# Attention: a third bank for the scores to be exponentiated, one bank for all jobs, values weighed two steps at a time

## The diff under test

The exponential's scores rotate through three banks (3, 4, 5). The values of two steps are weighed together, at every second step, in bank 6. All jobs use bank 7, in one order, and each waits until the job before has been read. Preparation jobs and their reading by ScalarE move to the middle of a step; the jobs of the other kind are spread over other steps. A fourth buffer holds exponentials and a second one holds sums.

```diff
-        PT = [PT2[:, 0], PT2[:, 1], core.GY[:, at:at + GH * QH].rearrange("p (h t) -> p h t", h=GH)]
+        PT = [PT2[:, 0], PT2[:, 1], core.GY[:, at:at + GH * QH].rearrange("p (h t) -> p h t", h=GH), sb("exp_scores", [P, GH, QH])]
+        NPT = len(PT)
...
-        SB, XB = 3, 2
+        SB, XB = 3, 3
+        VB, JB = 6, 7
...
-        B6 = {1: "o21"} | {2 + j: f"tail{j}" for j in range(TB + 1)} | {
-            9: "m1", 10: "o00", 13: "o01", 19: "o10", 21: "m2", 25: "o11", 31: "o20", 33: "m0"}
+        B6 = {2: "o21", 4: "tail0", 6: "tail1", 8: "tail2", 9: "m1", 10: "tail3", 12: "tail4", 14: "tail5", 15: "tail6",
+              16: "o00", 17: "o01", 20: "o10", 21: "m2", 26: "o11", 31: "o20", 33: "m0"}
...
         def prep_bank(j, banks):
-            return 7 if banks == 1 else 6 + j % 2
+            return JB if banks == 1 else VB + j % 2
+
+        def jobs_at(M, first, last):
+
+            found = []
+            if not last and 0 <= M - PREP_AT < JOBS:
+                found.append(M - PREP_AT)
+            if M in B6 and not (first and B6[M] in LATE) and not (last and B6[M] == "m0"):
+                found.append(B6[M])
+            return found
...
                 def weigh_values(b, M):
+                    weigh_block(b, M)
+                    weigh_block(b, M + 1)
+
+                def weigh_block(b, M):
                     g, half, j = M // MICRO, M % MICRO // TB, M % TB
                     if M % MICRO == 0:
                         pe.wait_ge(v_full, b * NG + (g + 1))
-                    pe.wait_ge(exp_set, b * (M_ALL * GH) + ((M + 1) * GH + XB))
+                    if j % 2 == 0:
+                        pe.wait_ge(exp_set, b * (M_ALL * GH) + ((M + 2) * GH + XB))
                     if j == 0:
                         pe.wait_ge(ov_set, b * (2 * NG) + (2 * g + half + 1))
                     for h in range(GH):
-                        mm = nc.tensor.matmul(ps[32 * h:32 * h + 32, 5, 0:QH], V[:, j, g * GH + h, :], PT[M % 3][:, h, :],
+                        mm = nc.tensor.matmul(ps[32 * h:32 * h + 32, VB, 0:QH], V[:, j, g * GH + h, :], PT[M % NPT][:, h, :],
                                               start=(j == 0), stop=(j == TB - 1))
                     mm.then_inc(pv_done, 1)
 
+                def job_bank_free(b, job):
+
+                    if isinstance(job, str):
+                        pe.wait_ge(b6_free, b6(b, job) + 2)
+                    elif job <= TB:
+                        pe.wait_ge(prep_free, (b + 1) * (TB + 1) + (job + 2))
+                    else:
+                        pe.wait_ge(r_set, (b + 1) * 6 + (job - TB + 1))
...
                             exp_scores(b, M, q)
                             if more:
                                 scores(mb, t, q)
-                            if q == 1 and M > 0:
-                                weigh_values(b, M - 1)
+                            if q == 1:
+                                jobs(b, M, first, last, True)
+                            if q == 1 and M > 0 and M % 2 == 0:
+                                weigh_values(b, M - 2)
                             if q == 1 and M == 0 and not first:
-                                weigh_values(b - 1, M_ALL - 1)
-                        if M in B6 and not (first and M < 2 + TB + 1) and not (last and B6[M] == "m0"):
-                            bank6_job(b, B6[M])
-                        if not last and 0 <= M - PREP_AT < JOBS:
-                            prep_job(b + 1, M - PREP_AT)
+                                weigh_values(b - 1, M_ALL - 2)
+                        jobs(b, M, first, last, False)
+
+                def jobs(b, M, first, last, prep):
+                    for job in jobs_at(M, first, last):
+                        if isinstance(job, str) == prep:
+                            continue
+                        before = job_before(M, job, first, last)
+                        if before is not None:
+                            job_bank_free(b, before)
...
+                        if prep:
+                            prep_job(b + 1, job)
+                        else:
+                            bank6_job(b, job)
...
-                            nc.scalar.activation(PT[M % 3][:, h, :], ps[:, SB + c % XB, 0:QH], ACT.Exp, scale=HD ** -0.5).then_inc(exp_set, 1)
+                            nc.scalar.activation(PT[M % NPT][:, h, :], ps[:, SB + c % XB, 0:QH], ACT.Exp, scale=HD ** -0.5).then_inc(exp_set, 1)
+                            if h == 1 and not last and 0 <= M - PREP_AT < JOBS:
+                                read_prep(b + 1, M - PREP_AT)
...
-                        if not last and 0 <= M - PREP_AT < JOBS:
-                            read_prep(b + 1, M - PREP_AT)
...
+                        if not last and TB < M - PREP_AT < JOBS:
+                            rest(b + 1, M - PREP_AT)
                         if more:
                             maxima(mb, t, 1)
...
-                        if not last and TB < M - PREP_AT < JOBS:
-                            rest(b + 1, M - PREP_AT)
```

More of the change, by code:

```diff
@@ L768, in attention_phase @@
         at += TB * D
-        PT = [PT2[:, 0], PT2[:, 1], core.GY[:, at:at + GH * QH].rearrange("p (h t) -> p h t", h=GH)]
+        PT = [PT2[:, 0], PT2[:, 1], core.GY[:, at:at + GH * QH].rearrange("p (h t) -> p h t", h=GH), sb("exp_scores", [P, GH, QH])]
+        NPT = len(PT)
         at += GH * QH
         parts = core.GY[:, at:at + 9 * S // 2].bitcast(BF16).rearrange("p (k j t) -> p k j t", k=3, j=3)
+        at += 9 * S // 2
+        ov = core.GY[:, at:at + 2 * QH].rearrange("p (u t) -> p u t", u=2)
         qkv_w = sb("qkv_w", [HALF, 2, 3 * D])
@@ L783, in attention_phase @@
         nm_parts = sb("minus_max_parts", [GH * TB, NG, 3, P], BF16)
-        ov = sb("numer_denom", [P, QH])
         rc = sb("recip_denom", [P, HB, GH])
@@ L807, in attention_phase @@
         MIDDLE = {PREP_AT + TB + 4 + 2 * t: t for t in range(3)}
-        B6 = {1: "o21"} | {2 + j: f"tail{j}" for j in range(TB + 1)} | {
-            9: "m1", 10: "o00", 13: "o01", 19: "o10", 21: "m2", 25: "o11", 31: "o20", 33: "m0"}
+        B6 = {2: "o21", 4: "tail0", 6: "tail1", 8: "tail2", 9: "m1", 10: "tail3", 12: "tail4", 14: "tail5", 15: "tail6",
+              16: "o00", 17: "o01", 20: "o10", 21: "m2", 26: "o11", 31: "o20", 33: "m0"}
+        assert len(B6) == 16 and TB == 6
         ORDER = list(B6.values())
-        LATE = TB + 2
+        LATE = ["o21"] + [f"tail{j}" for j in range(TB + 1)]
+        FIRST = [what for what in ORDER if what not in LATE]
+        STAT_AT = 18
         def b6(b, what):
@@ L819, in b6, with job_before @@
                 return 0
-            none = 1 if isinstance(b, int) and b == B else 0
-            return b * len(ORDER) + (ORDER.index(what) - LATE + 1 - none)
-        def prep_bank(j, banks):
-            return 7 if banks == 1 else 6 + j % 2
+            if isinstance(b, int) and b == 0:
+                return 1 + FIRST.index(what)
+            if isinstance(b, int) and b == B:
+                return len(FIRST) + (B - 1) * len(ORDER) + LATE.index(what)
+            return b * len(ORDER) + (1 + len(FIRST) - len(ORDER) + ORDER.index(what))
+        def prep_bank(j, banks):
+            return JB if banks == 1 else VB + j % 2
[6 more added lines that the diff above has]
+            return found
+        def job_before(M, job, first, last):
+            own = jobs_at(M, first, last)
+            if own.index(job) > 0:
+                return own[own.index(job) - 1]
+            for m in range(M - 1, -1, -1):
+                if jobs_at(m, first, last):
+                    return jobs_at(m, first, last)[-1]
+            return None
         def ahead(b, M):
@@ L919, in place_values @@
                         if before is not None:
-                            pool.wait_ge(pv_done, before * M_ALL + ((g + 1) * MICRO + 3))
+                            pool.wait_ge(pv_done, before * M_ALL + ((g + 1) * MICRO + NPT))
                         nc.gpsimd.tensor_tensor(V[:, :, hs, 0:HD], VN[:, :, g * GH * HD:(g + 1) * GH * HD].rearrange("p i (h c) -> p i h c", h=GH),
@@ L939, in prep_job @@
                     bank = prep_bank(j, banks)
[L940 to L946, removed]
+                    if banks == 2:
+                        if 0 < j <= TB + 1:
+                            pe.wait_ge(prep_free, nb * (TB + 1) + j)
+                        if j == 0:
+                            pe.wait_ge(r_set, nb * 6 + 1)
+                        if j > TB + 1:
+                            pe.wait_ge(r_set, nb * 6 + (j - TB - 1))
                     if j < TB:
@@ L991, in weigh_values @@
                     for h in range(GH):
-                        mm = nc.tensor.matmul(ps[32 * h:32 * h + 32, 5, 0:QH], V[:, j, g * GH + h, :], PT[M % 3][:, h, :],
+                        mm = nc.tensor.matmul(ps[32 * h:32 * h + 32, VB, 0:QH], V[:, j, g * GH + h, :], PT[M % NPT][:, h, :],
```

(69 more changed lines are left out.)

## The computation

```python
h = _ln(x, ln1_g, ln1_b)
qkv = (h @ qkv_w).reshape(B, S, 3, HEADS, hd).transpose(2, 0, 3, 1, 4)
q, k, v = (qkv[0], qkv[1], qkv[2])
att = jax.nn.softmax(jnp.einsum('bhqd,bhkd->bhqk', q, k) * hd ** (-0.5), axis=-1)
o = jnp.einsum('bhqk,bhkd->bhqd', att, v).transpose(0, 2, 1, 3).reshape(B, S, D)
x = x + o @ proj_w + proj_b
```

## Baseline

| | before |
|---|---|
| time, median of 3 runs | 2234.5 us (2232.51 to 2236.65) |
| span of the profiled execution | 2237.3 us |
| PE busy | 1868.0 us, 83% |
| DVE busy | 1309.1 us, 59% |
| ACT busy | 819.1 us, 37% |
| PE, DVE, ACT busy in 900 to 1100 us of the span | 190.46, 154.32, 129.95 of 200 us |

### One profiled run, no edit

The page is one execution under the profiler, slowest core; times in us unless marked ns, Lnnn a source line. Parts: engine busy times, 40 slices in busy tenths (PEclk is TensorE's granted clock), DMA queues, the critical chain, the costliest instruction groups (busy, mean ns, idle before and its releaser), DMA issues. The chain is left out here.

```text
span 2237.3 us, 40415 instructions
## 1 busy us (share of the span) xinstructions
PE 1868.0 (83%) x11148; PEld 1160.1 (52%) x11149; DVE 1309.1 (59%) x3394; ACT 819.1 (37%) x1814; POOL 353.3 (16%) x328
## 2 busy tenths in 40 slices
PE   4997987569999999999999996443299999999990
PEld 3776876314343434353535332432177777777770
DVE  4675349367877787777777881655233333333335
ACT  0442112117666666666666764221011111111110
POOL 1000111311010101010100010565311111111120
PEclk7998998559999999999999998555599999999995
DMA  3003840051322131313030300344111111111107
GB/s 106 1 0 102 243 123 0 11 96 40 58 47 52 39 58 37 61 34 64 27 70 22 70 7 3 92 127 123 56 36 36 35 39 35 35 39 36 35 26 255
DMA packets 121833, 132.95 MB, mean 59 GB/s; under 512 B 16029, under 2 KB 115753, under 8 KB 121722
## 3 DMA queue, kind: packets, MB, share of 16 engines
q1 hardware_dynamic: 100746, 102.29, 19.3%
q0 software_dynamic: 9984, 20.51, 2.7%
q10 hardware_dynamic: 10992, 9.01, 1.3%
HBM read 90.86 MB, written 40.46 MB: 59 GB/s over the span
## 5 line engine op out<-in xcount | busy, mean ns | idle before, releaser
L1140 DVE TENSOR_REDUCE half_max<-ps 128x1 f32<-128x384 f32 x1152 | 574.0, 551 | 149.2 <-PE ps L972 128.5
L972 PE MATMUL ps<-short_then_w 96*128 96x384 bf16 x1152 | 391.4, 342 | 28.3 <-DMA short_then_w<-qk_parts 18.2
L981 PE MATMUL ps<-short_then_w 99*128 99x384 bf16 x1152 | 385.6, 337 | 33.5 <-ACT short_then_w L1095 15.5
L1095 ACT ACTIVATE short_then_w<-ps 128x384 f32<-128x384 f32 x768 | 336.3, 490 | 123.0 <-PE ps L981 101.2
L981 PEld LDWEIGHTS ps<-short_then_w 99*128 99x128 bf16 x1152 | 110.8, 97 | 353.5 <-ACT short_then_w L1095 205.6
L1633 PE MATMUL ps<-short_then_w,x_hT 96*128 (+1 forms) x832 | 289.0, 489 | 0.4 <-issue 0.4
L1664 ACT ACTIVATE hidden<-ps 128x768 f32<-128x768 f32 x104 | 84.3, 811 | 480.2 <-PE ps L1633 480.2
L1685 DVE COPY hiddenT<-ps 128x768 f32<-128x768 f32 x104 | 99.6, 958 | 232.6 <-PE ps L1640 232.5
L1649 PE MATMUL ps<-gate_then_w,hiddenT 128*128 x1248 | 220.3, 326 | 0.9 <-DVE slot_out L1693 0.8
L1649 PEld LDWEIGHTS ps<-gate_then_w,hiddenT 128*128 128x128 f32 x1248 | 200.4, 190 | 1.4 <-issue 1.4
L1633 PEld LDWEIGHTS ps<-short_then_w,x_hT 96*128 96x128 f32 (+1 forms) x832 | 150.9, 191 | 85.5 <-issue 2.6
(11 more groups left out here) (196 smaller groups left out, 2387.7 us busy)
## 6 DMA issues: line engine op xcount, KB each, us to landing
short_then_w<-qk_parts SPq DMA_DIRECT2D x288, 96.0 KB, 3.8
toeplitz<-filt_rows SPq DMA_DIRECT2D x48, 512.0 KB, 5.3
qk_parts<-gate_then_w SPq DMA_DIRECT2D x24, 576.0 KB, 3.0
slot_rows<-slot_x SPq DMA_DIRECT2D x104, 96.5 KB, 1.9
expert_rows<-tok_y SPq DMA_DIRECT2D x16, 576.0 KB, 10.1
short_then_w<-in_w SPq DMA_DIRECT2D x8, 576.0 KB
gate_then_w<-in_w SPq DMA_DIRECT2D x8, 576.0 KB
out_dram<-h_resid ACTq DMA_DIRECT2D x8, 576.0 KB, 7.7
```

Source lines behind the costliest of these rows:

```text
L972: nc.tensor.matmul(ps[:, k % SB, 0:QH], QS[0:SPLIT, g * GH + h, i * P:(i + 1) * P], KS[0:SPLIT, g * GH + h, half * QH:(half + 1) * QH], st ...
L981: nc.tensor.matmul(ps[:, SB + c % XB, 0:QH], KS[:, g * GH + h, j * P:(j + 1) * P], QS[:, g * GH + h, half * QH:(half + 1) * QH], start=Tru ...
L1095: nc.scalar.activation(PT[M % 3][:, h, :], ps[:, SB + c % XB, 0:QH], ACT.Exp, scale=HD ** -0.5).then_inc(exp_set, 1)
L1140: nc.vector.tensor_reduce(mx[:, g, k // 2, k % 2:k % 2 + 1], ps[:, k % SB, 0:QH], AX.X, ALU.max).then_inc(mx_set, 1)
```

## On the chip

| | before | changed |
|---|---|---|
| time, median of 4 | 2233.51 us (2230.98 to 2236.65) | 2255.3 us (2251.9 to 2257.77) |
| ratio to before | | 1.01, interval 1.0085 to 1.0116 |
| span of the profiled execution | 2237.3 us | 2249.9 us |
| from the first to the last score block for the exponential | 876.1 us | 890.6 us |
| the same, each of the six batches in the middle (mean) | 112.8 us | 115.6 us |

The last two rows are worked out from the starts of these blocks in the two traces. In the kernel before these blocks run from 496 to 1372 us of the span, so the attention ends later than the 1300 us given above. The whole loss lies there: the two traced executions differ by 12.6 us in all, less than the 21.8 us between the medians, and by 14.5 us in this stretch.

What follows compares the result with a forecast made beforehand. The prediction took TensorE, in a loop with ScalarE, to bound the attention; undisturbed-step and double-weighing gains less the job bank's cost gave net 4 us in each of 8 batches, 32 us, hence 2202 us, 8 times in 10 between 2168 and 2240.

Steps and rivals of the forecast that it cites:

- A loop of TensorE and ScalarE sets an undisturbed step, one without a job, at 2.52 us, and a third bank opens it: Undisturbed attention step: TensorE's next exponential scores wait until ScalarE leaves their bank; 2.52 us, with TensorE holes of about 0.4 us.
- Two steps with one weighing take about 4.6 us, in a chain of weighing, six exponentials and hand-over: Undisturbed steps: 1.5 us weighing, 0.37 us until ScalarE starts, 2.6 us exponentials, 0.1 us hand-over; 4.6 in place of 5.04 us.
- The maxima on VectorE still fit: VectorE in two undisturbed steps: eight maxima of 0.49 us each still fit into about 4.6 us.
- The undisturbed steps gain 3 to 4 us a batch, and the double weighing gives some tenths more in the steps with jobs: Attention batch: 14 to 18 undisturbed steps gain 3 to 4 us; job steps gain only some tenths from double weighing.
- The one job bank takes a part back: Attention jobs: handing one bank from job to job reduces the gain to net 4 us in each of 8 batches.
- The way to slower named in the prediction: TensorE waits for the job bank's reader, 0.76 us at 13 jobs in 7 batches: 69 us, near 2271 us; slower 0.20.

## Looking back

### Why the prediction was wrong

The forecast was 32 us less; the kernel took 22 us more. The main cause is the double weighing, by the grouping of two steps' work: with the values weighed after every step and the rest of the change in place the kernel took 2214.1 us, 0.9928 of the time before; weighed singly but as late as in the changed kernel it took 2215.5 us; as changed it took 2255.3 us, 1.01. Put alone into the kernel before, the double weighing made it 1.0116. Put in one after the other, the parts of the change came to this, as ratios to before. The one job bank with the new places and order of the jobs, still with two banks for the exponential and single weighing: +0.0085 (about 19 us lost; 2253.0 us measured). The third bank on top of that: 0.9928 - 1.0085 = -0.0157 (about 35 us gained). The double weighing on top of both: 1.01 - 0.9928 = +0.0172 (about 38 us lost).

- *A loop of TensorE and ScalarE sets an undisturbed step, one without a job, at 2.52 us, and a third bank opens it.* Right. With single weighing the third bank brings such a step from 2.52 to 2.20 us, more than the 0.22 us forecast for the whole change, and is worth about 35 us.
- *Two steps with one weighing take about 4.6 us, in a chain of weighing, six exponentials and hand-over.* Nearly right in size (4.71 us), but by luck. The six exponentials ended 4.21 us after the start of the weighing, sooner than forecast; the next weighing began 0.50 us later, not 0.1, because TensorE was still sending pairs of blocks at VectorE's pace. And the two single steps that it replaces would have been 2 x 2.20 = 4.41 us. The estimate compared the double weighing with the old step, never with the third bank alone, and so credited it with a gain that was the bank's.
- *The maxima on VectorE still fit.* This failed. Eight maxima (3.81 us) fit into 4.7 us as a sum, but not as an order: after a weighing VectorE and ScalarE have stood 0.90 and 1.50 us, and then get eight pairs in a row with three banks each, and the pairs come at 0.46 us instead of 0.33. Single weighing, even two steps late, sends four pairs in a row, and in undisturbed steps TensorE does not wait between them.
- *The undisturbed steps gain 3 to 4 us a batch, and the double weighing gives some tenths more in the steps with jobs.* The second half is the step that turned the sign. In the five pairs of steps of a middle batch that have no job, the changed kernel gained 0.6 us (26.7 to 26.1), and in the other 13 pairs it lost 3.4 us (86.1 to 89.5); with single weighing these 13 took 85.3 us. The double weighing does save TensorE work, 1.43 us in place of 2 x 0.78. But in the kernel before, 0.78 us of weighing and the jobs were breaks after every two pairs, in which ScalarE and VectorE could empty their banks; a step without weighing loses one of its breaks. Over the whole attention TensorE's matmuls waited 32.3 us for maxima, against 18.0 with single weighing, and 7.1 against 2.8 us for the transfers that bring the maxima of a group into place. With the double weighing alone in the kernel before, where the exponential has two banks, they waited 40.9 us for exponentials instead (19.0 before) and 10.3 us for the transfers (2.4 before); there the undisturbed pair of steps stayed as it was (5.00 against 5.03 us), and the loss lies mostly in pairs of steps with a job. That the lost breaks are what makes these steps longer fits the waits, but no run isolates it, and the waits named account for part of the 38 us only.
- *The one job bank takes a part back of 32 us.* Its direction was right. With the new places and order it costs about 19 us. How much of that is the bank and how much the places was not separated; the change also moved VectorE's statistics of the last batch from steps 11 to 16 to steps 18 to 23, and their part is open too.
- *The way to slower named in the prediction*, TensorE waiting for its reader at each of 91 jobs, 69 us in all, was not what did it: in the changed kernel TensorE's matmuls waited 8.3 us for readers of jobs on VectorE in the whole attention, and with the one job bank kept and the weighing single the kernel was faster than before. With a bank of their own for the preparation jobs, the weighing double and the exponential back to two banks it still took 2262 us.

The Trainium skill, page "Perfetto Trace Analysis", section "Matmul Optimizations", asks that all eight PSUM banks be in use. The runs agree in one pair: with one bank idle 2253.0 us, with that bank as the third for the exponential 2214.1 us, both with single weighing. They also show that it is not enough: the kernel before and the changed one use all eight as well, at 2233.5 and 2255.3 us, and with double weighing and four banks for the maxima all eight in use gave 2275.3 us. The same page, section "Identifying the Most-Contended Engine", says that matmul busy time is a poor measure of how near TensorE is to its limit. The traces agree: in the 200 us from 900 to 1100 us TensorE was busy 190.46 us before and 189.55 us with single weighing, which is faster by 16 us.

### What to carry to other kernels

Where one engine fills banks for several readers, its work that fills none is a break in which the readers catch up. Spread such work: merging two short breaks into one long one can cost more than the change-over it saves, as here, when the row of blocks between two breaks is longer than the readers' banks cover. A sum of busy times that fits into a period does not show that a loop fits; count how many blocks go out in a row between breaks and compare with the banks of each reader. When a change has several parts, price each part against the kernel with the other parts already in, not against the old one.

### What the runs showed of the hardware that was not expected

Four matmuls of 128x384 f32 side by side, on 32 output columns each (eight records in the trace), took 0.78 us until the next matmul could start, and eight of them, in two rounds on the same bank, 1.43 us, both at a granted clock of 1.00: joining two rounds saves only 0.13 us of 2 x 0.78. Over the 144 joins of the layer that is at most about 19 us (estimate), half of the 38 us that the double weighing cost.
